# One copy moved to VectorE, one bias moved to ScalarE, and some gathers put later, in a graph network layer

**Trace summary.** One profiled execution on the slowest core, in us unless ns is written; L12 is line 12 of the kernel. 1 busy time (PEld: TensorE's weight loads), 2 busy tenths in 40 slices (PEclk: granted clock), 3 DMA queues, 4 the chain that ended last, 5 costly groups with the idle time before them and its releaser, 6 DMA issues.

```text
span 711.1 us, 16600 instructions
## 1 busy us (share of the span) xinstructions
PE 672.6 (95%) x5241; PEld 645.1 (91%) x5241; DVE 634.8 (89%) x1377; ACT 599.8 (84%) x1283; POOL 462.1 (65%) x527
## 2 busy tenths in 40 slices
PE   4899999999999999899999999999999999999990
PEld 3689998899999999898999999999999999999990
DVE  6999999788999999579999999999999899999980
ACT  4577779799999999799898888889888889999970
POOL 2099967756777777307777777777777777762221
PEclk9999999999999999999999999999999999999996
DMA  6755558888878888769777787777877689999741
GB/s 211 276 204 178 177 179 300 275 268 286 275 273 298 287 292 237 253 217 347 215 257 240 240 254 239 242 229 242 243 251 243 220 270 352 358 353 325 246 175 52
DMA packets 68617, 179.16 MB, mean 252 GB/s; under 512 B 10461, under 2 KB 27256, under 8 KB 68534
## 3 DMA queue, kind: packets, MB, share of 16 engines
q1 hardware_dynamic: 48582, 125.53, 51.4%
q0 software_dynamic: 19536, 51.79, 23.4%
q10 hardware_dynamic: 416, 0.79, 0.3%
HBM read 101.08 MB, written 78.56 MB: 253 GB/s over the span
## 4 chain that ended last, share of the span: by engine, by line
PE 59%; POOL 14%; DVE 13%; issue 5%; DMA 4%; ACT 3%; SPq 0%; POOLq 0%; DVEq 0%; ACTq 0%
PE psO L1124 35%; PE psT L1081 12%; POOL gs L479 10%; PE psO L1137 6%; DVE tiles L749 4%; PE psO L1107 3%; PE psO L1113 3%; DVE raw L658 3%; DVE xr L937 3%; POOL orow L485 3%; DMA gs<-in_x_dram,gidx 2%; POOL w_b L473 1%; ACT h L564 1%; DVE hT_b L927 1%; DMA xr<-in_x_dram 1%
## 5 line engine op out<-in xcount | busy, mean ns | idle before, releaser
L564 ACT ACTIVATE h<-xr,nmean,rstd 128x256 f32<-128x256 f32 x392 | 212.5, 592 | 28.8 <-DVE nmean L668 28.5
L927 DVE TENSOR_TENSOR hT_b<-psT,hT_a 128x512 fp32r<-128x512 f32 x274 | 186.9, 682 | 23.4 <-ACT hT_a L572 20.6
L1081 PE MATMUL psT<-ident,h 128*128 128x128 f32 x1200 | 182.0, 275 | 10.8 <-ACT h L564 10.8
L572 ACT ACTIVATE hT_a<-psT 128x512 fp32r<-128x512 f32 x274 | 161.0, 588 | 22.0 <-PE psT L1081 18.1
L1124 PE MATMUL psO<-wr_a,hT_a 128*128 128x256 f32 x880 | 170.8, 316 | 0.3 <-ACT hT_a L572 0.2
L1081 PEld LDWEIGHTS psT<-ident,h 128*128 128x128 f32 x1200 | 143.9, 142 | 23.1 <-issue 9.7
L1124 PE MATMUL psO<-wr_a,hT_b 128*128 128x256 f32 x880 | 143.0, 285 | 3.8 <-DVE hT_b L927 3.7
L536 POOL DMA_INDIRECT out_dram<-orow,oidx x99 | 97.6, 986 | 70.4 <-SPq L410 37.2
L1124 PE MATMUL psO<-wr_b,hT_a 128*128 128x256 f32 x880 | 140.8, 282 | 0.0
L937 DVE SCALAR_TENSOR_TENSOR xr<-psO,xr 128x512 f32<-128x512 f32 x196 | 133.5, 681 | 5.9 <-PE psO L1124 5.4
L479 POOL DMA_INDIRECT gs<-in_x_dram,gidx x108 | 106.9, 990 | 41.1 <-issue 31.1
(11 more groups left out here) (177 smaller groups left out, 815.1 us busy)
## 6 DMA issues: line engine op xcount, KB each, us to landing
out_dram<-xr SPq DMA_DIRECT2D x98, 512.0 KB, 3.6
xr<-in_x_dram SPq DMA_DIRECT2D x97, 512.0 KB, 6.0
msgs<-gs SPq DMA_DIRECT2D x18, 768.0 KB, 5.0
smat<-dsts SPq DMA_DIRECT2D x25, 256.0 KB, 6.1
gs<-in_L_gnn_W_dram SPq DMA_DIRECT2D x2, 1024.0 KB, 13.0
gs<-in_x_dram,gidx POOLq DMA_INDIRECT x108
orow<-in_x_dram,gidx POOLq DMA_INDIRECT x100, 4.3
gs<-msgs,midx POOLq DMA_INDIRECT x100, 4.3
```

The costliest lines, as they stand in the source:

```text
L564: ins = A.activation(h[j.n % 2][:, c, :], rows1, ACT.Relu, scale=rstd[u][:, t:t + 1], bias=nmean[u][:, t:t + 1])
L572: A.activation(into[j.n % 2][:, :, :], psT[j.n % 2][:, :, :], ACT.Copy).then_inc(hT_ready, 1)
L927: V.tensor_tensor(hT_b[j.n % 2][:, :, :], psT[j.n % 2][:, :, :], hT_a[j.n % 2][:, :, :].bitcast(F32), ALU.subtract).then_inc(hb_ready, 1)
L1081: ins = nc.tensor.transpose(psT[j.n % 2][:, t * KC + k, :], h[j.n % 2][:, t, k * P:(k + 1) * P], ident[:, :])
```

**Old kernel.**

- median of three: 712.57 us (711.03 to 714.24)
- profiled execution: 712.93 us, span 711.1 us
- granted TensorE clock, mean: 0.986
- PE / DVE / ACT / POOL busy: 95% / 89% / 84% / 65%
- chain that ended last: PE 59%, POOL 14%, DVE 13%

**Task.**

```python
def reference(x, src, dst, edge_type_8, W, W_root, bias):
    # x 50000x256 f32, 12500 edges sorted by dst, 8 edge types, W 8x256x256
    h = jnp.maximum(_layernorm(x, axis=-1), 0.0)
    seg = dst * 8 + edge_type
    sums = segment_sum(h[src], seg, num_segments=n * 8)
    cnt = segment_sum(ones_like(src), seg, num_segments=n * 8)
    mean = (sums / jnp.maximum(cnt, 1.0)[:, None]).reshape(n, 8, 256)
    out = jnp.einsum('nri,rio->no', mean, W) + h @ W_root + bias
    return x + jax.nn.relu(out)
```

**Modification.** Of the three message pairs in a message step, ScalarE copies two out of PSUM, and VectorE the third (before, ScalarE copied all three). The second dense pair of each message step gets its bias from ScalarE in place of the bias matmul on TensorE. GpSimd no longer issues two block gathers behind each message step's gathers from the eighth step on (22 in all); all blocks that fit are gathered behind the last message gather.

```diff
--- before.py
+++ after.py
@@ -22,8 +22,6 @@
 BIG = 1 << 20
 EPS = 1e-05
 SORT_BLOCKS = 10
-
-AHEAD0, AHEAD = 7, 2
 BATCH = 5
 RING = 2 * SORT_BLOCKS
 
@@ -35,11 +33,11 @@
 
 SPLIT = {PRE: (), SORT: (1,), LINK: (0, 1), MSG: (0, 1), BRIDGE: (0, 1), AGG: (0, 1), ROOT: (0, 1)}
 
-COPIED = (0, 1, 2)
+COPIED = (0, 1)
 
 WPARTS = 8
 
-SEEDED = {PRE: (), SORT: (0, 1), LINK: (0, 1), MSG: (), BRIDGE: (0, 1), AGG: (0, 1), ROOT: (1,)}
+SEEDED = {PRE: (), SORT: (0, 1), LINK: (0, 1), MSG: (1,), BRIDGE: (0, 1), AGG: (0, 1), ROOT: (1,)}
 PRE_STEPS, LINK_STEPS, BRIDGE_STEPS = 4, 6, 4
 
 
@@ -500,13 +498,9 @@
                 st = pl.step(s)
                 wait(pool, m_out[st.slot], 16 * st.turn)
                 gather_x(st)
-                if st.nth == AHEAD0 - 1:
-                    pool.wait_ge(s_turned, 3)
-                    pool.sem_inc(fetches, 1)
-                if st.nth >= AHEAD0:
-                    for b in range(AHEAD * (st.nth - AHEAD0), AHEAD * (st.nth + 1 - AHEAD0)):
-                        gather_block(b)
-            for b in range(AHEAD * (MSTEPS - AHEAD0), free_after_sort):
+            pool.wait_ge(s_turned, 3)
+            pool.sem_inc(fetches, 1)
+            for b in range(free_after_sort):
                 gather_block(b)
             fetched = free_after_sort
             for u in range(MSLOTS):
```

**Effect.** Run time stayed within half a per cent, down by 0.43%.

| | before | after |
|---|---|---|
| median of nine runs | 712.38 us (710.99 to 715.02) | 709.14 us (706.66 to 710.87) |
| profiled execution | 712.93 us, span 711.1 us | 708.23 us, span 706.4 us |
| granted TensorE clock, mean | 0.986 | 0.991 |

The ratio of after to before is 0.9957, with a 95% interval of 0.9939 to 0.9976: 3.1 us or 0.43% faster.

The account below looks back on a forecast made before the run. TensorE was taken to limit most message steps and the stages behind, VectorE the steps with two scans. Savings of 3.6 and 3.7 us less 4.7 us lost gave 2.6 us saved: 709.8 us, range 704.5 to 715.

Parts of the forecast that it names:

- message rows no longer land late: Message stage: moving block gathers back removes TensorE's 2.7 us stand and about 1 us of slower matmuls, 3.7 us saved.
- The moved gathers cost nothing: GpSimd: the moved block gathers should cost nothing, as it idles 26.7 us before it may gather messages.
- The bias matmul off TensorE: Message steps: one bias matmul less, 0.21 us in 17 to 18 steps, saves 3.6 us where TensorE is the limit.
- The copy on VectorE: Message steps: about 0.6 us more each, free in light steps, paid in five steps with two scans; 4.7 us lost.
- The sum of terms: Whole kernel: 3.6 + 3.7 - 4.7 = 2.6 us saved, which should reach the end.
- The route to slower: Light message steps too: VectorE's queue delays hT_b, TensorE gaps about 0.4 us a step, near 717 us; slower given 0.18.

Follow-up runs that it names:

- the first experiments: Four kernels run beside each other on one chip with 23 runs of the kernel before, whose median was 710.76 us.

**Why the prediction was right.**

The forecast was 709.8 us (704.5 to 715), 2.6 us faster; measured were 709.14 us against 712.38 us, 3.2 us faster, ratio 0.9957 (0.9939 to 0.9976). The balance came out; its terms were partly other than forecast. Two small slips in its sums change nothing: its rows give 9.77 us for a step of five jobs and not 9.73 (such steps took 9.72 to 9.74 us), and 712.57 less 2.6 is 710.0.

**The main cause: message rows no longer land late.** Before, GpSimd issued eight gathers behind each other in each of the later message steps, six for messages and two for blocks, at 1.25 us each: 10.0 us a round at best, 10.7 on average from the ninth message step to the last (177.19 to 273.12 us for nine rounds), where a step of the other engines takes 9.7 to 10.1 us. It fell behind step by step, until the last rows came 4.0 us after VectorE wanted them. VectorE, working in order, gave TensorE its operand late, TensorE stood 2.7 us, the granted clock fell (0.87 from 280 to 292 us), and one step took 14.2 us. After, it takes 9.8 us. With the gathers moved alone the kernel took 707.16 us beside 710.76, ratio 0.9952, as much as the full change gains. With one block a step in place of two it gained the same (0.9957), and with three it lost 1.7% (722.39 us), VectorE waiting 14.0 us for message rows. The term was forecast at 3.7 us; the run with the gathers alone measured 3.4 us by its ratio, 3.6 between the medians.

GpSimd's timeline of before shows the ends of the nine rounds and the last message gather; the chain shows when its rows land:

```profile
177.19 0.94 POOL L479 DMA_INDIRECT gs<-in_x_dram,gidx  x1 [0.56 <-DMA msgs<-gs]
...
273.12 0.94 POOL L479 DMA_INDIRECT gs<-in_x_dram,gidx  x1 [0.30 <-issue]
...
278.11 0.95 POOL L479 DMA_INDIRECT gs<-in_x_dram,gidx  x1 [0.30 <-issue]
279.36 0.95 POOL L479 DMA_INDIRECT gs<-in_x_dram,gidx  x1 [0.30 <-issue]
```

```profile
279.36 8.62 DMA gs<-in_x_dram,gidx
...
288.62 0.68 DVE hT_b L927
...
289.35 1.22 PE psO L1124 x4
```

In GpSimd's timeline the instruction at 279.36 us is 0.95 us long, and the rows land 8.6 us after its start. The Trainium skill, "Perfetto Trace Analysis", section "DMA Instruction — SWDGE (GPSIMD)", says that the profiled end of such an instruction is the end of descriptor generation and not of the data's movement. This trace agrees that it is not the end of the movement. The 8.6 us are also long in themselves: the block gathers of this kernel took 4.3 us to land in the median, and at that the last rows would have come at about 283.7 us, before VectorE asked at 284.0. So in this execution a late issue and a slow landing met. The share of each was not tried apart; with the gathers moved alone the last gather went out at 270.28 us, 9.1 us earlier.

**The moved gathers cost nothing: right.** GpSimd had 26.7 us of idle time before it may gather messages; after, 4.8 us of it are left, and it starts on them at 314.82 us, before at 319.50. From the first selection matrix of the aggregation to the end the two kernels take the same time (379.8 and 379.7 us).

**The bias matmul off TensorE: right in kind, forecast at 3.6 us, measured 2.8 us.** Light steps went from 9.74 us to between 9.51 and 9.60 us. Without the bias on ScalarE, all else as after, the ratio was 0.9996 (0.9983 to 1.0009) against 0.9957. The 3.6 us counted every step, and the next term took back what the steps bound by VectorE do not keep; the intervals are too wide to say how much that is.

**The copy on VectorE: the loss came, but the steps before had been read wrongly.** It was forecast to lose 4.7 us in the steps where VectorE has scans beside its work: 6.6 us above TensorE's own time, where 1.9 us were said to be lost there before already, as VectorE's round took 10.10 us. That round went to 10.68 us, as forecast. But it had not set the steps before: the six with side work took 9.72 to 9.93 us each, together only 0.4 us more than at 9.73. After, they took 10.27 to 10.55 us, together 5.4 us more than at 9.52. The difference by these traces is 5.0 us, near the 4.7.

Against leaving the copy on ScalarE the price is smaller: with all three message copies there, all else as after, the ratio was 0.9917, so the copy on VectorE costs 0.4%, 2.8 us; on top of the gathers alone it is 3.1 us. ScalarE then is nearly full, busy 39.4 of 40 us, and the steps are mostly 9.7 to 9.9 us long. In the change itself, which takes a copy from ScalarE and gives it a bias, its work stayed about the same, as forecast (37.5 us of 40 before, 37.3 after, from 180 us on).

**The sum of terms.** Copy and bias on top of the moved gathers were forecast to cost 1.1 us together (4.7 less 3.6); measured, they do nothing clear of noise (0.9957 against 0.9952, about 0.4 us). So the sum came out. It was partly luck: the two readings of VectorE's steps, 1.9 us lost before and 6.6 after, were both more than 1 us too high (0.4 and 5.4 by the six steps), which cancelled for the most part, and the late landing was taken from a single execution. Nor do the parts add when each is tried alone. Without the moved gathers copy and bias gained 0.26% (0.9974, interval 0.9960 to 0.9989), as in that kernel's trace the last rows were late no more: VectorE asked for them 2.1 us later, and they landed 1.7 us earlier. The two parts alone gain 0.48% and 0.26%, and together 0.43%, for they overlap in the wait that they take away. How much of the 3.1 us belongs to which part thus depends on the order in which they are added.

**The route to slower,** small gaps of TensorE in every step, about 0.4 us each, did not come in the light steps, but it did in the steps with side work. TensorE's own row hides such gaps. The windows of after from 180 to 220 us:

```profile
180.00:220.00 40.00, 39.88 (x325) 38.12 (x325) 39.35 (x77) 37.31 (x76) 23.88 (x25) 1.00 0.78 259
```

Matmuls are busy 39.88 of 40 us, as before (40.00), though fewer are done: 325 against 338, of which only four or so are the bias matmuls taken away. Weight loads are busy 38.12 us, before 39.55. The Trainium skill, "Perfetto Trace Analysis", section "Identifying the Most-Contended Engine", tells to judge TensorE's headroom by the share of peak arithmetic or by the busy time of its weight loads, and not by its matmuls' busy time; this trace agrees.

**What is not the change's.** In the profiled executions the granted clock from 130 to 136 us was 0.72 before and 1.00 after, after TensorE had stood 1.8 and 1.4 us for the first message rows, and the first message step took 10.9 and 9.7 us. Nothing of the change acts as early as that stand. The fall is absent with the gathers moved alone, but it is there with the gathers moved and the copy on VectorE, and there with copy and bias alone: it does not follow the change. It is part of why the profiled executions differ by 4.7 us and the medians only by 3.2; what decides whether it falls was not tried.

The gain does not hang on the clock. In four of its 23 executions beside the first experiments the kernel before had a mean granted clock of 0.991, as after in its profiled execution; these took 709.76 to 711.03 us. The kernel with the gathers moved alone took 706.15 to 707.64 us in the four of its six executions at 0.990 or 0.991. How the late step looks in an execution in which the clock does not fall was not traced.

**What to carry to other kernels.**

A queue that issues in order and without a pause is a clock of its own: compare its round (instructions times their spacing) with the step of the engines it feeds, and if it is longer, count at which step the slots' lead is used up. Work that is needed later belongs behind work that is needed now, or as much of it between as the round allows: here one block was free, two cost 0.5%, three another 1.7%. The rule for the round is drawn from this kernel alone. Two edits that both relieve the same wait do not add, so price each one on top of the other, and price an instruction moved between two nearly full engines at both ends.

**What had not been expected.**

Slowing VectorE helped to hide the late rows: with copy and bias moved but the gathers left in place VectorE asked for them 2.1 us later, they landed 1.7 us earlier, and it waited 0.16 us in place of 3.98. So with the bias matmul gone as well the kernel was 0.26% faster than before, for all its longer steps. And ScalarE, at 84% busy over the span, is a limit of the message stage: with one instruction more a step it was busy 39.4 of 40 us, and TensorE's steps came mostly to 9.7 to 9.9 us, where the shortest with the same matmuls took 9.51.
